# A fused cross-attention and gated feed-forward block: another order of the matmuls, transposes and row maxima within each half of a chunk

### What does this kernel compute?

```python
def att(q_input, kv_input, mask, ...):           # 16 heads of 16
    q = q_input @ W_Q + b_Q; k = kv_input @ W_K + b_K; v = kv_input @ W_V + b_V
    sim = einsum('bhqd,bhkd->bhqk', q, k) / sqrt(D_H)
    sim = where(mask[:, None, None, :], neg_inf, sim)
    out = einsum('bhqk,bhkd->bhqd', softmax(sim, axis=-1), v)
    return out.transpose(0, 2, 1, 3).reshape(B, LQ, 256) @ W_O + b_O
def ffn(x, w_gate, w_up, w_down):                # 256 -> 768 -> 256, weights int / 127
    return (silu(x @ wg.T) * (x @ wu.T)) @ wd.T
x = x + tanh(g_xattn[0]) * att(layernorm(x), ctx_1024, mask, ...)
x = x + tanh(g_ffn[0]) * ffn(layernorm(x), ...)
# x: 4 x 1024 x 256 f32; ctx_1024: 4 x 154 x 256 f32
```

### What does the change do?

PE, DVE and ACT do the same work in another order within a half. On PE the values' rests of the half before come after two scores with no maxima between, the units of maxima stand later and each by itself, the output projection is split into four parts, and other units and the last score stand between the two pieces of values. On DVE the two block transposes come before any maxima of the half, and their inversion after the third unit. On ACT the copies of the queries and of the output projection are placed anew. A maxima unit is no longer computed half beside each of two scores. The load of x for chunk 5 is issued before the loop, and so are the later ones one chunk earlier; the row statistics wait for those of the chunk before.

```diff
             stack_q(1, 1)
             load_x(4)
             stack_max(0, 1)
+            load_x(5)
 
             for c in range(CHUNKS):
 
@@ -437,8 +434,8 @@
                     if c + 1 < CHUNKS:
                         stack_q(c + 1, 1)
                     bounce_max(c, 1)
-                    if c + 4 < CHUNKS:
-                        load_x(c + 4)
+                    if c + 5 < CHUNKS:
+                        load_x(c + 5)
                     stack_max(c, 1)
...
                         exp_step(half, k)
-                        if k == 4 and c + 2 < CHUNKS:
-                            q_copy(c + 2, t)
-                            q_full(c + 2, t)
-                        if k == 7 and half >= OUT_LAG:
-                            o_copy(half - OUT_LAG)
                         if k == 9 and c + 1 < CHUNKS:
                             max_scale(c + 1, t)
+                        if k == 5 and c + 2 < CHUNKS:
+                            q_copy(c + 2, t)
+                        if k == 6 and c + 2 < CHUNKS:
+                            q_full(c + 2, t)
+                        if k == 6 and half >= OUT_LAG:
+                            o_copy(half - OUT_LAG)
...
+                if n:
+
+                    dve.wait_ge(stats_done, n)
...
+            def max_units(n, t, first_unit, count):
+                if n < CHUNKS:
+                    for v in range(first_unit, first_unit + count):
+                        max_unit(n, t, v)
...
-                    for j in range(STEPS // 2):
-                        if j == 1 and half:
-                            turn(half - 1, 0)
-                            turn(half - 1, 1)
-                            invert(half - 1)
-                        for v in MAX_UNITS[j] if c + 1 < CHUNKS else ():
-                            max_unit(c + 1, t, v)
-                        if j == 0 and half and (half + 1) // DT < CHUNKS:
-                            max_rows((half + 1) // DT, (half + 1) % DT)
-                        if j in (2, 3) and c + 4 < PREPARED:
-                            rows_stats(c + 4, [2 * t + j - 2])
-                        if j == 4 and half:
-                            turn_back(half - 1)
-                        if j == 4 and t == 1 and c + 4 < PREPARED:
-                            stats_end(c + 4)
-                        if half == HALVES - 2 and j == 2:
...
-                        if half == HALVES - 1 and j == 2:
...
+                    if half and (half + 1) // DT < CHUNKS:
+                        max_rows((half + 1) // DT, (half + 1) % DT)
+                    if c + 4 < PREPARED:
+                        rows_stats(c + 4, [2 * t])
+                    if half:
+                        turn(half - 1, 0)
+                        turn(half - 1, 1)
+                    max_units(c + 1, t, 0, 1)
+                    if c + 4 < PREPARED:
+                        rows_stats(c + 4, [2 * t + 1])
+                    max_units(c + 1, t, 1, 2)
+                    if half:
+                        invert(half - 1)
+                    max_units(c + 1, t, 3, 3)
+                    if half == HALVES - 2:
...
+                    if half == HALVES - 1:
...
+                    if t == 1 and c + 4 < PREPARED:
+                        stats_end(c + 4)
+                    max_units(c + 1, t, 6, 2)
+                    if half:
+                        turn_back(half - 1)
...
-            def scores_and_maxima(c, t, j, units):
-
-                scores(c, t, 2 * j)
-                if units:
-                    max_free(c + 1, t, units[0])
-                    max_half(c + 1, t, units[0], 1)
-                scores(c, t, 2 * j + 1)
-                if units:
-                    max_half(c + 1, t, units[0], 0).then_inc(mx_psum, 1)
-                for v in units[1:]:
-                    max_unit(c + 1, t, v)
...
-            def out_project(c, u, dst, tiles=range(2)):
-                for i in tiles:
-                    q0 = P * (2 * u + i)
+            def out_part(i, dst, tile, k):
+                c, u = divmod(i, DT)
+                q0 = P * (2 * u + tile)
+                last = pe.matmul(dst[:, DIM * tile:DIM * tile + DIM], att_t[:, c % 2, k, q0:q0 + P], wo[:, k, :],
+                                 start=(k == 0), stop=(k == DT - 1))
+                if tile == 1 and k == DT - 1:
+                    last.then_inc(o_psum, 1)
+
+            def out_project(i, dst):
+                for tile in range(2):
                     for k in range(DT):
-                        last = pe.matmul(dst[:, DIM * i:DIM * i + DIM], att_t[:, c % 2, k, q0:q0 + P], wo[:, k, :],
-                                         start=(k == 0), stop=(k == DT - 1))
-                if 1 in tiles:
-                    last.then_inc(o_psum, 1)
+                        out_part(i, dst, tile, k)
+
+            def out_of(half, tile, k):
+                i = half - OUT_LAG
+                if i < 0:
+                    return
+                if tile == 0 and k == 0:
+                    pe.wait_ge(pv_turned, GROUPS * half)
+                    pe.wait_ge(att_ready, DT * (i // 2) + 2)
+                out_part(i, acc[1], tile, k)
+
+            def queries(c, t, k):
+                half = DT * c + t
+                if c + 2 >= CHUNKS:
+                    return
+                if k == 0:
+                    pe.wait_ge(xt_landed, 16 * (c + 1))
+
+                    if half:
+                        pe.wait_ge(pv_turned, GROUPS * (half - 1) + 1)
+                    else:
+                        pe.wait_ge(q_lo_first, DT + 1)
+                q_project(c + 2, t, [k])
+
+            def first_values(c, t):
+                half = DT * c + t
+                if c + 2 < CHUNKS:
+                    pe.wait_ge(q_f_done, half + 1)
+                else:
+                    pe.wait_ge(pv_turned, GROUPS * (half - 1) + 1)
+                values(half, 0)
+
+            def second_values(c, t):
+                half = DT * c + t
+                if half >= OUT_LAG:
+                    pe.wait_ge(o_copied, half - OUT_LAG + 1)
+                elif half:
+                    pe.wait_ge(pv_turned, GROUPS * half)
+                else:
+                    pe.wait_ge(q_lo_first, DT + 2)
+                values(half, 1)
...
-                    for j in range(STEPS // 2):
-                        scores_and_maxima(c, t, j, MAX_UNITS[j] if c + 1 < CHUNKS else ())
-                        if j == 0 and half:
-                            rest_values(half - 1)
-                        if j in (1, 2) and c + 2 < CHUNKS:
-                            if j == 1:
-                                if c:
-                                    pe.wait_ge(xt_landed, 16 * (c + 1))
-                                else:
-                                    pe.wait_ge(xt_landed, 16)
-
-                                if half:
-                                    pe.wait_ge(pv_turned, GROUPS * (half - 1) + 1)
-                                else:
-                                    pe.wait_ge(q_lo_first, DT + 1)
-                            q_project(c + 2, t, [j - 1])
-                        if j in (2, 3) and half >= OUT_LAG:
-                            i = half - OUT_LAG
-                            if j == 2:
-                                pe.wait_ge(pv_turned, GROUPS * half)
-                                pe.wait_ge(att_ready, DT * (i // 2) + 2)
-                            out_project(i // 2, i % 2, acc[1], [j - 2])
-                        if j == 4:
-                            if c + 2 < CHUNKS:
-                                pe.wait_ge(q_f_done, half + 1)
-                            else:
-                                pe.wait_ge(pv_turned, GROUPS * (half - 1) + 1)
-                            values(half, 0)
-                            if half >= OUT_LAG:
-                                pe.wait_ge(o_copied, half - OUT_LAG + 1)
-                            elif half:
-                                pe.wait_ge(pv_turned, GROUPS * half)
-                            else:
-                                pe.wait_ge(q_lo_first, DT + 2)
-                            values(half, 1)
-                        if half == HALVES - 1 and j == 0:
-                            pe.wait_ge(wide_found, 2)
-                            pe.matmul(mx[1][0:1, 1, 0:2], ones_col[:], w_wide[:], start=True, stop=True).then_inc(wide_counted, 1)
+                    scores(c, t, 0)
+                    scores(c, t, 1)
+                    if half:
+                        rest_values(half - 1)
+                    if half == HALVES - 1:
+                        pe.wait_ge(wide_found, 2)
+                        pe.matmul(mx[1][0:1, 1, 0:2], ones_col[:], w_wide[:], start=True, stop=True).then_inc(wide_counted, 1)
+                    scores(c, t, 2)
+                    scores(c, t, 3)
+                    max_unit(c + 1, t, 0)
+                    max_unit(c + 1, t, 1)
+                    queries(c, t, 0)
```

(66 more changed lines are left out.)

### Where does the old version spend its time?

How to read it: one execution, slowest core, us unless ns; L and a number is a source line. 1 busy time by engine, 2 the same in 40 slices (tenths; PEclk the granted TensorE clock), 3 DMA queues, 4 the chain that set the end, 5 groups by cost and what they waited for, 6 DMA issues and landing times. The chain is left out here.

```text
span 386.8 us, 6501 instructions
## 1 busy us (share of the span) xinstructions
PE 324.0 (84%) x2406; PEld 161.4 (42%) x2406; DVE 265.4 (69%) x511; ACT 182.8 (47%) x352; POOL 177.9 (46%) x153
## 2 busy tenths in 40 slices
PE   0986568678888889888898899889999999999983
PEld 0643122222433334333344233435564655655652
DVE  3856564865777866778676667359898788784661
ACT  1354034644565575655664467155445343353440
POOL 6288654464687676876646426213413413220000
PEclk9999755986999999999996799999999999999998
DMA  7568563163352736346361030003041240531111
GB/s 212 157 204 192 121 155 107 37 158 84 84 146 50 175 100 173 90 131 131 86 179 42 2 59 0 2 0 58 0 110 55 55 108 3 108 90 20 55 56 58
DMA packets 60642, 35.32 MB, mean 91 GB/s; under 512 B 35832, under 2 KB 59816, under 8 KB 60608
## 3 DMA queue, kind: packets, MB, share of 16 engines
q1 hardware_dynamic: 59840, 34.46, 35.5%
q0 software_dynamic: 208, 0.15, 0.5%
q10 hardware_dynamic: 560, 0.26, 0.3%
HBM read 15.85 MB, written 11.60 MB: 71 GB/s over the span
## 5 line engine op out<-in xcount | busy, mean ns | idle before, releaser
L804 DVE TENSOR_REDUCE neg_max<-mx 128x4 f32<-128x616 f32 x128 | 95.5, 788 | 53.2 <-PE mx L916 53.2
L627 ACT ACTIVATE probs<-st_bank 128x512 f32<-128x512 f32 x160 | 88.6, 597 | 56.9 <-PE st_bank L958 54.6
L916 PE MATMUL mx<-k_stack,q_stack 49*128 49x154 f16 x512 | 56.0, 244 | 19.0 <-DVE neg_max L804 11.0
L1442 DVE SCALAR_TENSOR_TENSOR n_hidden<-n_up_bank,n_silu 128x512 f32<-128x512 f32 x48 | 32.6, 681 | 28.5 <-PE n_up_bank L1469 24.6
L1393 ACT ACTIVATE n_silu<-n_gate_bank 128x512 f32<-128x512 f32 x48 | 28.0, 595 | 50.8 <-PE n_gate_bank L1469 50.8
L1469 PE MATMUL n_gate_bank<-xt,w_gu 128*128 128x512 f16 x192 | 49.3, 379 | 1.8 <-PEq L339 1.8
L958 PE MATMUL st_bank<-q_stack,k_stack 50*128 50x512 f16 x128 | 39.7, 406 | 12.9 <-ACT probs L627 12.5
L1469 PE MATMUL n_up_bank<-xt,w_gu 128*128 128x512 f16 x192 | 49.3, 379 | 0.0
L916 PEld LDWEIGHTS mx<-k_stack,q_stack 49*128 49x128 f16 x512 | 25.9, 98 | 36.0 <-DVE neg_max L804 17.3
L1425 DVE TENSOR_TENSOR n_h_lo<-n_hidden,n_h_hi 128x512 f16<-128x512 f32 x48 | 38.9, 810 | 0.8
L549 POOL TENSOR_TENSOR att<-tp,inv 128x512 f32<-128x512 f32 x16 | 16.9, 1057 | 45.1 <-DVE inv L822 45.1
(11 more groups left out here) (131 smaller groups left out, 459.4 us busy)
## 6 DMA issues: line engine op xcount, KB each, us to landing
q_stack<-q_scratch SPq DMA_DIRECT2D x32, 192.0 KB, 3.4
x_sb<-in_x_dram SPq DMA_DIRECT2D x8, 512.0 KB, 4.8
q_scratch<-q_hi SPq DMA_DIRECT2D x32, 128.0 KB
out_dram<-x_sb SPq DMA_DIRECT2D x7, 512.0 KB, 3.3
q_scratch<-q_lo SPq DMA_DIRECT2D x16, 128.0 KB
k_stack<-k_scratch SPq DMA_DIRECT2D x4, 240.0 KB, 4.1
wi_gu<-in_w_gate_t_dram SPq DMA_DIRECT2D x1, 768.0 KB, 4.2
wi_gu<-in_w_up_t_dram SPq DMA_DIRECT2D x1, 768.0 KB, 4.5
```

What stands on the lines that cost most here:

```text
L627: act.activation(probs[:, k, :], st_bank[k % 2][:, :], ACT.Exp, scale=EXP_SCALE).then_inc(exp_done, 1)
L804: dve.tensor_reduce(neg_max[:, t, :, UNIT_PAIRS * w:UNIT_PAIRS * (w + 1), tile], mx[v % 2][:, :, 0:UNIT_PAIRS * KEYS].rearrange("q r (a k) ...
L916: last = pe.matmul(mx[v % 2][:, r, KEYS * a:KEYS * a + KEYS], q_stack[rows, parity, p, P * tile:P * tile + P], k_stack[rows, p, b, 0:KEYS] ...
L1442: dve.scalar_tensor_tensor(hidden[:, h % 2, :], up_bank[use % FFN_BANKS][:, :], HIDDEN_SCALE * WEIGHT_SCALE / X_SCALE, silu[:, use % FFN_B ...
```

### How fast was the old version?

| | |
|---|---|
| time, median of 3 | 386.96 us (386.6 to 387.12) |
| profiled execution: its time, its span | 388.55 us, 386.8 us |
| PE matmuls busy | 324.0 us, 84% |
| DVE busy | 265.4 us, 69% |
| ACT busy | 182.8 us, 47% |
| POOL busy | 177.9 us, 46% |
| mean granted TensorE clock; in tenths, by 40 slices of 9.67 us | 0.939; 9999755986999999999996799999999999999998 |
| one exponential step on ACT (L627), 160 of them | 597 ns |
| one row-maxima unit on DVE (L804), 128 of them | 788 ns |

### Faster or slower?

Change in run time: +5.1%.

The changed kernel took 405.78 us (405.2 to 408.85), the kernel before 386.78 us beside it: ratio 1.051, 95% interval 1.045 to 1.057. It is slower by 19 us, where 8.5 us less was forecast. The profiled execution has a span of 403.2 us, before 386.8.

What follows compares the result with a forecast made beforehand. PE was taken to set each half of 11.99 us, mostly with matmuls in series. A net 0.65 to 0.95 us over some 12 of 16 halves gave 8 to 11 us; 8.5 off 387.0 made 378.5 us, range 372.5 to 386.0.

Steps and rivals of the forecast that it cites:

- the forecast gain: Whole kernel: 8.5 us taken off 387.0 us, predicted 378.5 us; chance of being faster 0.80.
- PE's 1.86 us of idle time in a half: PE's waits before query projection (0.91), second group of maxima (0.29) and a score (0.66): first two go, most of the third.
- pairings lost: Scores no longer paired with maxima units on PE: up to 1.55 us, estimated with more switches at 0.9 to 1.2 a half.
- net 0.65 to 0.95 us a half: Each half where the change acts: idle time removed from PE less the loss from pairing and switches, 0.65 to 0.95 us.
- the whole sum, 8 to 11 us: Whole kernel: the net gain of 0.65 to 0.95 us a half over some 12 of the 16 halves.
- lost pairing and a clump of copies on ACT: Rival: lost pairing and PE's waits on ACT's clumped copies cost 2.1 us a half; +3 us, 390; chance of slower 0.14.
- The last two halves gain little: Last two halves: they have no maxima, so little gain was claimed; no size given.
- the rest is untouched: Feed-forward: claimed untouched by the change; no size given.

### Why was the prediction wrong?

**The main cause.** The change made PE wait for the DMA transpose that brings the normalised rows for the query projection, once per chunk in chunks 1 to 5: 3.38, 3.81, 2.19, 4.30 and 2.33 us, 16.0 us together. With each wait the granted clock fell from 2.4 to 1.2 GHz: within the wait or at its end in the three longer ones, 0.6 and 1.6 us after it in the two shorter ones. It stayed there for about 3 to 14 us. The five halves together are 29.5 us longer than halves without a wait (11.02 us, and 9.85 us where no output projection runs yet). PE's busy time in them, for the same matmuls, is 14.6 us more, which covers the 13.5 us beyond the waits. Up to 2.7 us of that may not be the wait's: with the transpose early the chunk 1 half still took 12.58 us, at a low clock and without a wait for xt. The rest of the execution is about 13 us shorter than before, so the span grew by 16.4 us.

With nothing changed but the transpose issued earlier in its queue, the new order took 377.8 us, where the kernel before took 384.6 beside it: 6.8 us less by the medians, and about 11 us less by the ratio (0.972, 0.963 to 0.981). The same move in the order before brought nothing (386.0 us, ratio 1.003), and a late transpose in the order before brought the same waits and the low clock (410.3 us, one execution). The order as changed is thus worth about the forecast gain; the late transpose turned it into a loss.

**How the transpose came to be late.** Three links, two of which the runs showed.

- It was issued 1.7 us later in the half: at 9.14 us before the change, at 10.87 us after. The new order puts the inversion of the sums behind three units of maxima on DVE. POOL multiplies by it, then adds a bias (2.35 us), and only then makes the low part of the queries; the sync queue (SyncE's DMA queue, SPq in the rows) sends that out before it comes to the transpose. Before the change the inversion began at 3.5 us of the half, after it at 5.3 us. With the inversion alone put back, the transpose was issued at 8.93 us and the kernel took 380.3 us, 0.987 (0.977 to 0.998) of the kernel before beside it, where the changed kernel had taken 405.8 us in the earlier session.
- It was needed 1.6 us earlier: a half is 0.97 us shorter and the block transposes, which the query projection also waits for, end 0.7 us sooner in it. This is read from the traces (15.0 us from the half's start before, 13.4 us after) and was not tried by itself.
- It takes 4.6 us to land. Before the change 5.9 us lay between issue and need, after it 2.5 us. That alone makes a wait of 2.1 us, and the two shortest waits are 2.19 and 2.33. In two chunks the landing itself took 6.1 and 6.6 us; other loads run beside it in most chunks, and why those two were slower stays open.

The lines that hold the margin of before, from the timeline of the kernel before, in a half that began at 141.89; the last line is from the next chunk:

```profile
145.41 0.35 DVE L822 RECIPROCAL inv<-tp 128x32 f32<-128x32 f32 x1
145.84 1.06 POOL L549 TENSOR_TENSOR att<-tp,inv 128x512 f32<-128x512 f32 x1 [2.79 <-DVE inv L822]
...
149.17 1.16 POOL L555 TENSOR_TENSOR q_lo<-q_f,q_hi 128x512 f16<-128x512 f32 x1
...
151.03 2.82 SPq L354 DMA_TRANSPOSE xt<-x  x1
...
180.87 0.13 PEld L904 LDWEIGHTS acc<-xt,wq_hi 128*128 128x128 f16 x2 [1.08 <-DMA xt<-x]
```

Issue at 151.03 plus 4.6 us is 155.6, and PE came to the query projection at 156.01: a margin of 0.4 us to PE's arrival and of 1.3 us to its real start at 156.92. No matmul waited for it, so the idle times of the matmuls do not name this transfer. Those of PE's weight loads do, once: in the next chunk it landed in 4.9 us, 0.1 us ahead of PE's arrival there, and the last line above puts the weight load's idle time down to xt. So the trace of before held a sign of it.

**Point by point.**

- *PE's 1.86 us of idle time in a half would mostly go, against 0.9 to 1.2 us for pairings lost; net 0.65 to 0.95 us a half.* Right, and slightly low: a half without a wait takes 11.02 us instead of 11.99, 0.97 less. PE's idle time in it fell from 1.86 to 0.16 us, and its busy time rose from 10.13 to 10.86 us, so the lost pairings and the added switches cost 0.73 us net, below the 0.9 to 1.2 us estimated.
- *That gain holds in 12 of 16 halves and is the whole sum, 8 to 11 us.* Wrong, and this is the step that failed: the sum put new waits at nothing, and the wait for the transpose with the low clock behind it came to 29.5 us in five halves. I counted the waits that stood in the row of before and asked of each whether it would go. I did not ask which transfers landed just in time and would now be met too early, nor what moving the inversion later does to POOL and the sync queue behind it.
- *The way to a slower kernel would be lost pairing and a clump of copies on ACT, 390 us.* The wrong rival. A half without a wait takes 11.02 us, the 0.73 us of lost pairings included, and with the transpose early the time was 377.8 us.
- *The last two halves gain little and the rest is untouched.* Not quite, and the differences nearly cancel. Halves 1 and 2 would be 7.3 us shorter without the wait; part of that is no gain of the order, since the profiled execution of the kernel before had a low clock there (0.87 and 0.75). Half 12 took 10.41 us instead of 15.18, where that execution had another low-clock stretch (0.66); half 14 took 11.96 instead of 8.03, at 0.71. The loop's second half starts 2.5 us later; ahead of it DVE's row statistics of chunk 4, which now stand before its first maxima, wait 7.22 us for x. Whether that is the cause is open: in the later session this start lay anywhere from 65.4 to 67.9 us in the old order and at 67.9 and 68.4 us in the new. None of these was tried alone.

### What carries over to other kernels?

When an order is tightened, list every transfer that PE needs once per round and write down two times for it: when it is issued and lands, and when it is needed. A transfer that lands 0.4 us ahead shows as no wait of a matmul and was the first to bind here; where it is issued in one round and needed in the next, as here, shortening the round by 1 us takes 1 us from its margin even if nothing else moves. Look at the waits of PE's weight loads too. When an instruction is moved later because its own reader has time, follow the chain behind that reader through the other engines to the next DMA issue. Price a new wait of PE above its own length: 16.0 us of waits cost 29.5 us here, and some 22 us of new waiting in the old order cost 28.4 us, so the surplus is no fixed factor.

### What did the runs show of the hardware?

The granted clock fell with waits much shorter than the work around them: in the changed kernel with waits of 2.19 to 4.30 us, in the new order with the inversion put back behind one of 1.69 us, from 171 us on. In the profiled run of the new order with the early transpose it fell to 1.2 GHz at about 195 us although PE had been idle for only 0.20 and 0.77 us in the 2 us before, and stayed there until about 208.5 us with PE nearly always busy; that half took 15.86 us:

```profile
193.65 0.39 PE L955 MATMUL st_bank<-q_stack,k_stack 50*128 50x512 f16 x1 [0.20 <-ACT probs L624]
194.81 0.31 PE L924 MATMUL mx<-k_stack,q_stack 49*128 49x154 f16 x4 [0.77 <-DVE neg_max L805]
...
195.47 2.07 PE L986 MATMUL acc<-wo,att_t 128*128 128x256 f32 x4
```

Idle times of 0.91, 0.29 and 0.66 us stood in the halves of the kernel before at a granted clock of 1.00, so such idle time alone does not decide it. What decided it stays open. The times of the new order with the early transpose spread from 373.1 to 384.8 us, and with them the mean granted clock of its executions from 0.950 to 0.920.

Two matmuls of the query projection, of 512 columns each, take 0.60 us together at the high clock where one takes 0.38 us, and 1.04 us at the low clock where one takes 0.63 us, so the second adds 0.22 and 0.41 us. The Trainium skill, "TensorE: Matmul & The Clock Gate", Part 1, gives 215.7 and 426.7 ns from start to start of such matmuls; the trace agrees with it at both levels.
